# Routed window attention on one core: two regions as a pair through scores, softmax and attend

## Chip, cores and metric

The kernel runs on one NeuronCore of a Trainium2 chip. TensorE is written PE here, VectorE DVE, ScalarE ACT, GpSimd POOL, and SP is the engine that queues the value loads. The metric is the device time of one execution in microseconds (us).

## What is computed

Eight images of 56 x 56 pixels with 256 channels are group-normalized, projected to q, k and v, and cut into 7 x 7 regions of 8 x 8 pixels. Each region picks the four regions whose mean key fits its mean query best and attends to their 256 pixels, with 8 heads of 32 channels. A depthwise 3 x 3 convolution of v is added, then an output projection and the input. All of it is float32.

```python
a_r = q_r @ k_r
_, idx_r = jax.lax.top_k(a_r, TOPK)
...
attn = jnp.einsum('bhnqd,bhnkd->bhnqk', qs * SCALE, key_g)
attn = jax.nn.softmax(attn, axis=-1)
out = jnp.einsum('bhnqk,bhnkd->bhnqd', attn, val_g)
...
out = out + lepe
out = jnp.einsum('nchw,oc->nohw', out, out_w) + out_b[None, :, None, None]
```

## The kernel before

The 392 regions (8 images of 49) go through one software pipeline. A step is one row of seven regions, and step `s` has seven slots, `rc` = 0 to 6. Slot `r` = 7s + rc holds one region's attention work and a share of the row work: projections of the row one image ahead, the output projection of the row behind, taps of the convolution. Which share stands in which slot is written out by hand in each engine's block, by `rc` and by the kind of the step (`step_kind`): "first" and "last" are the first and last row of an image, "full" and "short" the rows between, and "tail" is the last image, in which nothing is left to project but q and output rows.

One region takes these steps. PE multiplies queries and gathered keys (`scores`, L1113): 8 matmuls of 32 rows by 64 columns, which the trace counts as 16 records, as float32 takes two passes. They fill columns 0 to 255 of the four score banks `s_bank`, one bank for a pair of heads. DVE takes the negated maximum in two instructions of two banks (`maximum`, L852). ACT takes four exponentials, each with its sum (`exp`, L622). PE transposes the four blocks in two turns of four transposes (`turn_probs`, L1126) into the one bank `pt_bank`, and ACT copies each turn out (`probs_t_out`, L629); the next turn waits for that copy. PE multiplies with the values (`attend`, L1140): 16 matmuls of 32 columns, 32 records. The reciprocals of the sums go their own way: DVE inverts them (`invert`, L857) and spreads them over 128 columns (`spread`, L863), PE turns them (`turn_recips`, L1150), ACT copies them out (`recips_out`, L633), DVE multiplies (`normalize_o`, L870), and POOL adds the product to the convolution's row (`take_region`, L397).

In slot `r` PE's order is: first turn of region r, `scores(r + 1)`, `attend(r - 1)`, second turn of region r, the early part of the row work, `turn_recips(r)`, the late part. The scores of region r + 1 wait until the four exponentials of region r are done, since both use the same columns. Row work (`project` L1026, `project_out` L1040, `turn_v` L1068) is written into two chunk banks in turn. A chunk must be taken out before the chunk after next is written: by ACT (`q_out`, `k_out`, `v_out`, `vt_out`) or, for output rows, by DVE (`out_half`, L840). POOL gathers the keys of each region (`gather_keys`, L386), SP loads its values from DRAM (`select_values`, L325). Every engine runs its own list strictly in order.

## Time and profile before

| | |
|---|---|
| median of 3 runs | 1749.04 us (1747.19 to 1750.9) |
| span of the profiled execution | 1746.7 us |
| busy: PE, DVE, ACT, POOL | 97%, 87%, 84%, 67% |
| chain of waits that ended last | PE 62%, ACT 18%, DVE 13% |

The profile gives the profiled execution's own time as its span, from the first to the last instruction. The median of the runs is 2.3 us above it. The page counts busy time by engine, the chain of waits goes back from the last instruction to what released each step, the groups by line give counts and mean durations, and the timeline lists instructions in order of time. A timeline row that stands for several instructions runs from the first one's start to the last one's end, and neighbouring PE rows overlap by the matmul pipeline, so that the distance between two starts is what a row costs PE.

### The profile page before, as it was taken

The numbers are of one execution on the slowest core, as the hardware profiler recorded it, in microseconds if no ns is written. First come the engines' busy times: TensorE is split into PE (matmuls) and PEld (weight loads), VectorE is DVE, ScalarE is ACT, GpSimd is POOL, SyncE is SP. The second block draws the span as 40 slices with busy tenths as digits, with TensorE's granted clock in tenths as the row PEclk, the third lists the DMA queues.
The fourth block names the chain that finished last, engine by engine and source line by source line (L and its number), as shares of the span: only waits on it lengthen the run. The fifth ranks groups of instructions, "written<-read, shape, count | busy, mean of one in ns | idle before, by whom it ended". The sixth has DMA issues, their size and how long they took to land.

```text
span 1746.7 us, 76311 instructions
## 1 busy us (share of the span) xinstructions
PE 1689.8 (97%) x26568; PEld 1365.2 (78%) x26568; DVE 1527.7 (87%) x3327; ACT 1463.2 (84%) x4793; POOL 1169.5 (67%) x2548
## 2 busy tenths in 40 slices
PE   4999999999999999999999999999999999999997
PEld 4878887877878878778778778787777887777775
DVE  6588989898998999998898998989998888899994
ACT  2488888898888888888888888888888888887875
POOL 3266666677666776776767776667766666677873
PEclk9999999999999999999999999999999999999999
DMA  5234434343434443443444443434443334466664
GB/s 201 77 96 124 131 110 139 114 148 115 137 117 133 118 145 118 124 131 118 133 130 126 126 135 116 139 109 142 125 125 102 111 106 127 134 194 202 218 208 165
DMA packets 164649, 234.61 MB, mean 134 GB/s; under 512 B 19232, under 2 KB 146912, under 8 KB 164272
## 3 DMA queue, kind: packets, MB, share of 16 engines
q1 hardware_dynamic: 141408, 129.71, 25.6%
q0 software_dynamic: 22864, 100.02, 17.3%
q8 instruction: 219, 3.59, 0.9%
q14 instruction: 158, 1.29, 0.2%
HBM read 166.80 MB, written 62.85 MB: 131 GB/s over the span
## 4 chain that ended last, share of the span: by engine, by line
PE 62%; ACT 18%; DVE 13%; issue 4%; DMA 1%; POOL 0%; SPq 0%; ACTq 0%; POOLq 0%; DVEq 0%
PE chunk_bank L1026 17%; ACT probs L622 14%; PE pt_bank L1126 13%; PE s_bank L1113 13%; PE o_bank L1140 8%; DVE neg_max L852 6%; PE chunk_bank L1040 6%; DVE lepe L742 5%; PE chunk_bank L1068 2%; ACT probs_t L629 2%; PE o_bank L1150 1%; PE s_bank L1026 1%; ACT v_stage L594 1%; PE chunk_bank L1088 1%; DMA xn<-x_dram 1%
## 5 line engine op out<-in xcount | busy, mean ns | idle before, releaser
L622 ACT ACTIVATE probs<-s_bank,neg_max 128x256 f32<-128x256 f32 x1568 | 739.6, 484 | 154.8 <-DVE neg_max L852 154.5
L852 DVE TENSOR_REDUCE neg_max<-s_bank 128x2 f32<-128x512 f32 x784 | 506.2, 686 | 129.4 <-PE s_bank L1113 127.8
L742 DVE SCALAR_TENSOR_TENSOR lepe<-v_band,taps,lepe 128x448 f32<-128x448 f32 x896 | 611.3, 728 | 0.0
L386 POOL COPY k_sel<-k_all 128x128 f32 x1568 | 419.4, 311 | 269.2 <-PE s_bank L1113 257.8
L1026 PE MATMUL chunk_bank<-xn,wqkv 128*128 128x224 f32 x2544 | 568.7, 355 | 2.5 <-DVE xn L778 2.5
L629 ACT COPY probs_t<-pt_bank 128x512 f32<-128x512 f32 x784 | 467.3, 596 | 60.3 <-PE pt_bank L1126 58.9
L1126 PE MATMUL pt_bank<-ident,probs 128*128 128x128 f32 x3136 | 492.5, 280 | 0.2
L1026 PEld LDWEIGHTS chunk_bank<-xn,wqkv 128*128 128x128 f32 x2544 | 440.8, 192 | 8.7 <-DVE xn L778 2.6
L1126 PEld LDWEIGHTS pt_bank<-ident,probs 128*128 128x128 f32 x3136 | 358.5, 141 | 53.0 <-ACT probs_t L629 0.9
L397 POOL TENSOR_TENSOR lepe<-o_norm,lepe 128x128 f32<-128x128 f32 x392 | 248.2, 633 | 154.5 <-DVE o_norm L870 153.3
L622 ACT ACTIVATION_READ_ACCUMULATOR probs<-s_bank,neg_max 128x1 f32 x1568 | 332.4, 212 | 0.0
L1140 PEld LDWEIGHTS o_bank<-probs_t,v_sel 128*32 128x32 f32 x12544 | 193.2, 109 | 153.3 <-issue 148.8
L1113 PE MATMUL s_bank<-k_sel,q_all 32*64 32x256 f32 x6272 | 270.1, 400 | 16.9 <-ACT probs L622 6.9
L1140 PE MATMUL o_bank<-probs_t,v_sel 128*32 128x64 f32 x12544 | 256.6, 222 | 2.5 <-DMA v_sel<-v_dram 2.1
L1113 PEld LDWEIGHTS s_bank<-k_sel,q_all 32*64 32x64 f32 x6272 | 91.9, 129 | 91.5 <-ACT probs L622 57.8
L408 POOL TENSOR_SCALAR lepe<-v_band,taps,btap 128x448 f32<-128x448 f32 x112 | 161.5, 1443 | 0.0
L1040 PE MATMUL chunk_bank<-lepe,wout 128*128 128x224 f32 x696 | 150.9, 353 | 1.0 <-POOL lepe L397 1.0
L446 POOL TENSOR_SCALAR xn<-xn,rstd,shift 128x448 f32<-128x448 f32 x96 | 123.1, 1283 | 12.3 <-DVE shift_sum L813 12.3
L1040 PEld LDWEIGHTS chunk_bank<-lepe,wout 128*128 128x128 f32 x696 | 123.5, 190 | 2.3 <-POOL lepe L397 1.2
L863 DVE COPY recips<-rdenom 128x128 f32<-128x128 f32 x392 | 107.9, 275 | 13.7 <-DVE rdenom L857 0.3
L633 ACT COPY recips_t<-o_bank 128x128 f32<-128x128 f32 x392 | 113.9, 291 | 0.3 <-PE o_bank L1150 0.3
L1150 PE MATMUL o_bank<-ident,recips 128*128 128x128 f32 x392 | 108.2, 276 | 4.3 <-DVE o_norm L870 3.4
(78 smaller groups left out, 1306.4 us busy)
## 6 DMA issues: line engine op xcount, KB each, us to landing
v_sel<-v_dram SPq DMA_DIRECT2D x1568, 64.0 KB
xn<-x_dram POOLq DMA_DIRECT2D x56, 448.0 KB, 5.0
v_dram<-v_stage SPq DMA_DIRECT2D x112, 224.0 KB
resid<-x_dram POOLq DMA_DIRECT2D x31, 448.0 KB, 4.4
out_dram<-resid POOLq DMA_DIRECT2D x31, 448.0 KB
spill<-lepe POOLq DMA_DIRECT2D x25, 448.0 KB, 3.7
xn<-spill POOLq DMA_DIRECT2D x25, 448.0 KB, 6.5
resid<-x_dram POOLq DMA_DIRECT2D x25, 224.0 KB, 3.3
```

The source lines that it names most:

```text
L386: last = pool.tensor_copy(k_sel[:, r % K_SLOTS, :, RT * j:RT * (j + 1)], k_all[:, b % 2, :, bass.ds(reg[j] * RT, RT)])
L397: pool.tensor_tensor(cells, o_norm[:, r % 2, :].rearrange("p (k r c) -> p k r c", k=KC, r=RS), cells, ALU.add).then_inc(o_row_done, 1)
L408: pool.tensor_scalar(in_image(lepe[:, k, n % LEPE_RING, :]), v_band[:, n % BANDS, k, 1:1 + RS, 1:1 + W], taps[:, k, MID_TAP:MID_TAP + 1], ...
L622: act.activation(probs[:, u, :], s_bank[:, u, 0:KEYS], ACT.Exp, bias=neg_max[:, r % 2, u:u + 1], accum_out=denom[:, r % 2, u:u + 1]).then_ ...
L629: act.copy(probs_t[:, r % 2, hf, :], pt_bank[:, :]).then_inc(probs_t_evac, 1)
L742: ins = dve.scalar_tensor_tensor(row, v_band[:, n % BANDS, k, t // 3:t // 3 + RS, t % 3:t % 3 + W], taps[:, k, t:t + 1], row, ALU.mult, AL ...
L852: dve.tensor_reduce(neg_max[:, r % 2, 2 * hf:2 * hf + 2], s_bank[:, 2 * hf:2 * hf + 2, 0:KEYS], AX.X, ALU.max, negate=True).then_inc(max_d ...
L1026: ins = pe.matmul(bank_of(kind, n, k)[:, cols], wqkv[:, part, col:col + P], xn[:, part, n % X_RING, cols], start=(part == 0), stop=(part = ...
L1040: ins = pe.matmul(bank_of("out", g, m)[:, cols], wout[:, part, P * m:P * (m + 1)], lepe[:, part, g % LEPE_RING, cols], start=(part == 0), ...
L1113: last = pe.matmul(s_bank[RT * k:RT * (k + 1), u, 0:KEYS], q_all[s, g % Q_RING, k, rc, :], k_sel[s, r % K_SLOTS, k, :], start=True, stop=True)
L1126: t = pe.transpose(pt_bank[:, at:at + P], probs[:, u, P * c:P * (c + 1)], ident[:])
L1140: last = pe.matmul(o_bank[HD * u:HD * (u + 1), RT * k:RT * (k + 1)], v_sel[:, r % V_SLOTS, c, HD * head:HD * (head + 1)], probs_t[:, r % 2 ...
```

## The change

The regions of an image are grouped into 24 pairs and one that stays alone (`duos`): the first region of images 0 to 6, the last region of image 7. A body `h` now holds pair `h` and the row work of two slots. Within a body:

- `scores(h)` computes both regions in one run, the second into columns 256 to 511 of the same banks. It waits until all eight exponentials of the pair before are done.
- `maximum(h, j)` reads one bank with both regions: four instructions for a pair, one after the other, of the size that they had.
- `exp(h, j)` takes the two regions of one pair of heads: eight exponentials for a pair. `turn_probs` and `probs_t_out` run four times, still through one `pt_bank`.
- `attend(h - 1)` runs both regions in one run, and `turn_recips(h - 1)` stands right behind it.
- `invert`, `spread`, `recips_out` and `normalize_o` are one instruction for a pair. They work in place in `o_norm`, and the turned reciprocals stand in columns 256 to 511 of `o_bank`.
- Row work keeps its split into an early and a late part. A body runs early part, turn 0, late part, turn 1 for its first slot, then early part, turn 2, late part, turn 3 for its second.
- `v_sel` has four slots for three, the list of chosen regions is kept for one image for two, and the small matmuls for image statistics and affinities (`side`) move from `s_bank` to `o_bank`, with their waits.

PE, in the third row of the first image. The place is the slots rc = 2 and 3, s_bank holding scores, o_bank attention and turned reciprocals, pt_bank turned probabilities, chunk_bank row work. Before, one region and the start of the next:

```order
L1113 MATMUL s_bank<-k_sel,q_all 64x256 x8
L1140 MATMUL o_bank<-probs_t,v_sel 32x64 x16
L1126 MATMUL pt_bank<-ident,probs 128x128 x4
L1026 MATMUL chunk_bank<-xn,wqkv 128x224 x2
L1150 MATMUL o_bank<-ident,recips 128x128
L1026 MATMUL chunk_bank<-xn,wqkv 128x224 x3
L1126 MATMUL pt_bank<-ident,probs 128x128 x4
L1113 MATMUL s_bank<-k_sel,q_all 64x256 x8
L1140 MATMUL o_bank<-probs_t,v_sel 32x64 x16
```

Now, the whole body with these two slots:

```order
L1182 MATMUL s_bank<-k_sel,q_all 64x256 x16
L1217 MATMUL o_bank<-probs_t,v_sel 32x64 x32
L1225 MATMUL o_bank<-ident,o_norm 128x128 x2
L1088 MATMUL chunk_bank<-xn,wqkv 128x224 x2
L1199 MATMUL pt_bank<-ident,probs 128x128 x4
L1088 MATMUL chunk_bank<-xn,wqkv 128x224 x3
L1199 MATMUL pt_bank<-ident,probs 128x128 x4
L1088 MATMUL chunk_bank<-xn,wqkv 128x224
L1102 MATMUL chunk_bank<-lepe,wout 128x224 x2
L1199 MATMUL pt_bank<-ident,probs 128x128 x4
L1102 MATMUL chunk_bank<-lepe,wout 128x224 x2
L1199 MATMUL pt_bank<-ident,probs 128x128 x4
```

The scores stand in one run of 16 for two of 8 and the attends in one run of 32 for two of 16; four turns stand between scores and scores, and the last of them is next to the scores of the next pair.

ACT, at the same slots (k_all and v_band take chunks out). Before, two regions:

```order
L629 COPY probs_t<-pt_bank 128x512
L574 ACTIVATE k_all<-chunk_bank,bqkv 128x8x7x8
L622 ACTIVATE probs,denom<-s_bank,neg_max 128x256 x2
L629 COPY probs_t<-pt_bank 128x512
L622 ACTIVATE probs,denom<-s_bank,neg_max 128x256 x2
L633 COPY recips_t<-o_bank 128x128
L629 COPY probs_t<-pt_bank 128x512
L574 ACTIVATE k_all<-chunk_bank,bqkv 128x8x7x8
L622 ACTIVATE probs,denom<-s_bank,neg_max 128x256 x2
L629 COPY probs_t<-pt_bank 128x512
L622 ACTIVATE probs,denom<-s_bank,neg_max 128x256 x2
L633 COPY recips_t<-o_bank 128x128
```

Now, from the chunk of the first slot to the last turn of the pair:

```order
L628 ACTIVATE v_band<-chunk_bank,bqkv 128x8x56
L681 COPY probs_t<-pt_bank 128x512
L671 ACTIVATE probs,denom<-s_bank,neg_max 128x256 x2
L688 COPY o_norm<-o_bank 128x256
L671 ACTIVATE probs,denom<-s_bank,neg_max 128x256 x2
L681 COPY probs_t<-pt_bank 128x512
L618 ACTIVATE k_all<-chunk_bank,bqkv 128x8x7x8
L671 ACTIVATE probs,denom<-s_bank,neg_max 128x256 x2
L681 COPY probs_t<-pt_bank 128x512
L671 ACTIVATE probs,denom<-s_bank,neg_max 128x256 x2
L681 COPY probs_t<-pt_bank 128x512
```

In a body now the last copy of the pair before stands first, the reciprocals stand between the first and the second two exponentials, the second slot's chunk stands in the middle of the eight exponentials, and the copy of turn 2 stands behind the last of them.

The core of the diff (removed functions stand in the kernel above):

```diff
-V_SLOTS = 3
+V_SLOTS = 4
...
+DUOS = list(duos())
+DUO_OF = {first + i: h for h, (first, n) in enumerate(DUOS) for i in range(n)}
+BODIES = [(h, [first + i - 1 for i in range(n) if first + i]) for h, (first, n) in enumerate(DUOS)]
+BODIES += [(len(DUOS), [ALL - 1, ALL]), (len(DUOS) + 1, list(range(ALL + 1, STEPS * NWIN)))]
...
         def side(at, n):
-            return s_bank[:, HG - 1, KEYS + at:KEYS + at + n]
+            return o_bank[:, at:at + n]
...
+            for h, slots in BODIES:
+                for r in regions_of(h + 1):
+                    gather_keys(r)
+                for i, slot in enumerate(slots):
+                    s, rc = divmod(slot, NWIN)
+                    rr, kv, xr = s % NWIN, s + KV_LEAD, s + STAT_LEAD
+                    if i == min(1, len(slots) - 1):
+                        for r in regions_of(h - 1):
+                            take_region(r)
...
+            def exp(h, j):
+                if not is_duo(h):
+                    return
+                t = turns_before(h) + j
+                act.wait_ge(max_done, t + 1)
+                if t >= 2:
+                    act.wait_ge(probs_turned, t - 1)
+                if j == 0 and h >= 2:
+                    act.wait_ge(inv_done, h - 1)
+                for i, (u, at) in enumerate(heads_of(h, j)):
+                    col = 2 * j + i
+                    act.activation(probs[:, 2 * (j % 2) + i, :], s_bank[:, u, KEYS * at:KEYS * (at + 1)], ACT.Exp,
+                                   bias=neg_max[:, h % 2, col:col + 1],
+                                   accum_out=denom[:, h % 2, col:col + 1]).then_inc(exp_done, 1)
...
+            def probs_t_out(h, j):
+                if not is_duo(h):
+                    return
+                act.wait_ge(probs_turned, turns_before(h) + j + 1)
+                if j == 0 and h:
+                    act.wait_ge(attn_done, DUOS[h][0])
+                act.copy(probs_t[:, j, :], pt_bank[:, :]).then_inc(probs_t_evac, 1)
...
+            def recips_out(h):
+                if not is_duo(h):
+                    return
+                first, n = DUOS[h]
+                act.wait_ge(recips_turned, h + 1)
+                act.copy(o_norm[:, 0:n, :].rearrange("p i c -> p (i c)"), o_bank[:, DUO * P:(DUO + n) * P]
+                         ).then_inc(recips_evac, 1)
...
+            for h, slots in BODIES[1:]:
+                if slots:
+                    chunk_out(slots[0])
+                if is_duo(h - 1):
+                    probs_t_out(h - 1, turns_of(h - 1) - 1)
+                exp(h, 0)
+                recips_out(h - 1)
+                exp(h, 1)
+                probs_t_out(h, 0)
+                for slot in slots[1:]:
+                    chunk_out(slot)
+                if is_duo(h) and turns_of(h) == 2 * DUO:
+                    exp(h, 2)
+                    probs_t_out(h, 1)
+                    exp(h, 3)
+                    probs_t_out(h, 2)
...
+            def maximum(h, j):
+                first, n = DUOS[h]
+                dve.wait_ge(scores_done, first + n)
+                scored = (s_bank[:, j, 0:n * KEYS].rearrange("p (i c) -> p i c", i=n) if n == DUO
+                          else s_bank[:, 2 * j:2 * j + 2, 0:KEYS])
+                dve.tensor_reduce(neg_max[:, h % 2, 2 * j:2 * j + 2], scored, AX.X, ALU.max, negate=True
+                                  ).then_inc(max_done, 1)
+
+            def invert(h):
+                first, n = DUOS[h]
+                dve.wait_ge(exp_done, HG * (first + n))
+                dve.reciprocal(rdenom[:, h % 2, 0:n * HG], denom[:, h % 2, 0:n * HG]).then_inc(inv_done, 1)
+
+            def spread(h):
+                n = DUOS[h][1]
+                dve.wait_ge(inv_done, h + 1)
+                if h:
+                    dve.wait_ge(o_row_done, DUOS[h][0])
+                dve.tensor_copy(o_norm[:, 0:n, :].rearrange("p i (u d) -> p i u d", u=HG),
+                                rdenom[:, h % 2, 0:n * HG].rearrange("p (u i) -> p i u", i=n).unsqueeze(3)
+                                .to_broadcast([P, n, HG, HD])).then_inc(recips_done, 1)
...
+            def normalize_o(h):
+                n = DUOS[h][1]
+                dve.wait_ge(recips_evac, h + 1)
+                o = o_norm[:, 0:n, :].rearrange("p i c -> p (i c)")
+                dve.tensor_tensor(o, o_bank[:, 0:n * P], o, ALU.mult).then_inc(o_normed, 1)
...
+            for h, slots in BODIES[1:]:
+                if is_duo(h - 1):
+                    invert(h - 1)
+                    spread(h - 1)
+                if is_duo(h):
+                    for j in range(turns_of(h)):
+                        maximum(h, j)
+                if is_duo(h - 1):
+                    normalize_o(h - 1)
...
+            def scores(h):
+                if not is_duo(h):
+                    return
+                first, n = DUOS[h]
+                if h:
+                    pe.wait_ge(exp_done, HG * first)
+                for i in range(n):
+                    r = first + i
...
+                    for u in range(HG):
+                        s = slice(HD * u, HD * (u + 1))
+                        for k in range(KC):
+                            last = pe.matmul(s_bank[RT * k:RT * (k + 1), u, KEYS * i:KEYS * (i + 1)],
+                                             q_all[s, g % Q_RING, k, rc, :], k_sel[s, r % K_SLOTS, k, :],
+                                             start=True, stop=True)
+                    last.then_inc(scores_done, 1)
+
+            def turn_probs(h, j):
+                if not is_duo(h):
+                    return
+                t = turns_before(h) + j
+                if t:
+                    pe.wait_ge(probs_t_evac, t)
...
+                pe.wait_ge(exp_done, 2 * (t + 1))
+                for i in range(2):
...
+                        at = P * (CH * i + c)
+                        ins = pe.transpose(pt_bank[:, at:at + P], probs[:, 2 * (j % 2) + i, P * c:P * (c + 1)],
+                                           ident[:])
+                ins.then_inc(probs_turned, 1)
+
+            def attend(h):
+                first, n = DUOS[h]
+                if h:
+                    pe.wait_ge(o_normed, h)
+                pe.wait_ge(probs_t_evac, turns_before(h) + turns_of(h))
+                for i in range(n):
+                    r = first + i
+                    pe.wait_ge(v_sel_in[r % V_SLOTS], 16 * TOPK * (r // V_SLOTS + 1))
+                    for k in range(KC):
+                        for c in range(CH):
+                            for u in range(HG):
...
+                    last.then_inc(attn_done, 1)
+
+            def turn_recips(h):
+                pe.wait_ge(recips_done, h + 1)
+                for i in range(DUOS[h][1]):
+                    last = pe.transpose(o_bank[:, P * (DUO + i):P * (DUO + i + 1)],
+                                        o_norm[:, i, :], ident[:])
+                last.then_inc(recips_turned, 1)
...
+            for h, slots in BODIES[1:]:
+                scores(h)
+                if is_duo(h - 1):
+                    for slot in BODIES[h - 1][1]:
+                        image_read(slot)
+                    attend(h - 1)
+                    turn_recips(h - 1)
+                turn = 0
+                for slot in slots:
+                    early_part(slot)
+                    if is_duo(h):
+                        turn_probs(h, turn)
+                    image_part(slot)
+                    late_part(slot)
+                    if is_duo(h):
+                        turn_probs(h, turn + 1)
+                    turn += 2
```

## Rows read from the trace of the kernel before

**Rows 1.** Page: busy time by engine, and the chain that ended last, by engine.

```profile
PE 1689.8 (97%) x26568; PEld 1365.2 (78%) x26568; DVE 1527.7 (87%) x3327; ACT 1463.2 (84%) x4793; POOL 1169.5 (67%) x2548
...
PE 62%; ACT 18%; DVE 13%; issue 4%; DMA 1%; POOL 0%; SPq 0%; ACTq 0%; POOLq 0%; DVEq 0%
```

**Rows 2.** Timeline, PE: start us, us, operation xcount; one region of a full row.

```profile
806.56 0.69 PE L1113 MATMUL s_bank<-k_sel,q_all 32*64 32x256 f32 x16
807.18 0.65 PE L1140 MATMUL o_bank<-probs_t,v_sel 128*32 128x64 f32 x32
807.76 0.66 PE L1126 MATMUL pt_bank<-ident,probs 128*128 128x128 f32 x4
808.26 0.92 PE L1026 MATMUL chunk_bank<-xn,wqkv 128*128 128x224 f32 x4
809.01 0.27 PE L1150 MATMUL o_bank<-ident,recips 128*128 128x128 f32 x1
809.12 1.36 PE L1026 MATMUL chunk_bank<-xn,wqkv 128*128 128x224 f32 x6
810.32 0.60 PE L1126 MATMUL pt_bank<-ident,probs 128*128 128x128 f32 x4
810.85 0.69 PE L1113 MATMUL s_bank<-k_sel,q_all 32*64 32x256 f32 x16
```

**Rows 3.** Timeline, ACT, last image: one region without a chunk evacuation.

```profile
1604.77 0.47 ACT L622 ACTIVATE probs<-s_bank,neg_max 128x256 f32<-128x256 f32 x1 [0.93 <-DVE neg_max L852]
...
1605.24 0.47 ACT L622 ACTIVATE probs<-s_bank,neg_max 128x256 f32<-128x256 f32 x1
...
1605.69 0.58 ACT L629 COPY probs_t<-pt_bank 128x512 f32<-128x512 f32 x1
1606.15 0.49 ACT L622 ACTIVATE probs<-s_bank,neg_max 128x256 f32<-128x256 f32 x1
...
1606.61 0.49 ACT L622 ACTIVATE probs<-s_bank,neg_max 128x256 f32<-128x256 f32 x1
...
1607.06 0.29 ACT L633 COPY recips_t<-o_bank 128x128 f32<-128x128 f32 x1
1607.21 0.62 ACT L629 COPY probs_t<-pt_bank 128x512 f32<-128x512 f32 x1
1608.77 0.47 ACT L622 ACTIVATE probs<-s_bank,neg_max 128x256 f32<-128x256 f32 x1 [0.93 <-DVE neg_max L852]
```

**Rows 4.** Timeline, all engines: the two maxima and the first exponential behind rows 2.

```profile
807.35 1.29 DVE L852 TENSOR_REDUCE neg_max<-s_bank 128x2 f32<-128x512 f32 x2 [0.44 <-PE s_bank L1113]
...
808.08 0.47 ACT L622 ACTIVATE probs<-s_bank,neg_max 128x256 f32<-128x256 f32 x1 [0.29 <-DVE neg_max L852]
```

**Rows 5.** Timeline, ACT: two chunk evacuations back to back, then an exponential.

```profile
490.69 0.59 ACT L594 COPY v_stage<-chunk_bank 114x512 f32<-114x512 f32 x1
491.17 0.65 ACT L574 ACTIVATE k_all<-chunk_bank,bqkv 128x448 f32<-128x448 f32 x1
491.70 0.49 ACT L622 ACTIVATE probs<-s_bank,neg_max 128x256 f32<-128x256 f32 x1
```

**Rows 6.** Groups by line: out<-in xcount | busy us, mean ns | idle before, releasers.

```profile
L742 DVE SCALAR_TENSOR_TENSOR lepe<-v_band,taps,lepe 128x448 f32<-128x448 f32 x896 | 611.3, 728 | 0.0
...
L1140 PE MATMUL o_bank<-probs_t,v_sel 128*32 128x64 f32 x12544 | 256.6, 222 | 2.5 <-DMA v_sel<-v_dram 2.1 <-ACT probs L622 0.4
...
L840 DVE SCALAR_TENSOR_TENSOR resid<-chunk_bank,bout,resid 128x448 f32<-128x448 f32 x87 | 58.9, 677 | 21.0 <-PE chunk_bank L1040 20.5
```

**Rows 7.** Waits: engine, tile, releaser: us in total, times, longest us.

```profile
PEld o_bank L1140 <- issue: 148.8, 387, 0.4
...
PEld pt_bank L1126 <- ACT probs_t L629: 0.9, 2, 0.6
```

**Rows 8.** Timeline, PE: the first and the last scores run (there are 392).

```profile
83.99 0.69 PE L1113 MATMUL s_bank<-k_sel,q_all 32*64 32x256 f32 x16 [2.13 <-POOL k_sel L386]
...
1726.29 0.69 PE L1113 MATMUL s_bank<-k_sel,q_all 32*64 32x256 f32 x16
```

More of the change, by code:

```diff
@@ L61 @@
 QUARTERS = 2 * KC
+DUO = 2
 HALF = ROW // 2
@@ L70, in is_region, with duos, is_duo, regions_of @@
     return 0 <= r < ALL
+def duos():
+    for b in range(NB):
+        alone = 0 if b < NB - 1 else NREG - 1
+        i = 0
+        while i < NREG:
+            n = 1 if i == alone else DUO
+            yield b * NREG + i, n
+            i += n
+DUOS = list(duos())
+DUO_OF = {first + i: h for h, (first, n) in enumerate(DUOS) for i in range(n)}
+BODIES = [(h, [first + i - 1 for i in range(n) if first + i]) for h, (first, n) in enumerate(DUOS)]
+BODIES += [(len(DUOS), [ALL - 1, ALL]), (len(DUOS) + 1, list(range(ALL + 1, STEPS * NWIN)))]
+def is_duo(h):
+    return 0 <= h < len(DUOS)
+def regions_of(h):
+    return list(range(DUOS[h][0], sum(DUOS[h]))) if is_duo(h) else []
+def turns_before(h):
+    return 2 * DUOS[h][0]
+def turns_of(h):
+    return 2 * DUOS[h][1]
+def heads_of(h, j):
+    if DUOS[h][1] == DUO:
+        return [(j, 0), (j, 1)]
+    return [(2 * j, 0), (2 * j + 1, 0)]
+def turn_of(h, u, i):
+    return (u, i) if DUOS[h][1] == DUO else (u // 2, u % 2)
 def step_kind(s):
@@ new lines, in turn_probs @@
+                ins.then_inc(probs_turned, 1)
[10 more added lines that the diff above has]
+                            for u in range(HG):
+                                head = HG * k + u
+                                turn, half = turn_of(h, u, i)
+                                at = P * (CH * half + c) + RT * k
+                                last = pe.matmul(o_bank[HD * u:HD * (u + 1), P * i + RT * k:P * i + RT * (k + 1)],
+                                                 v_sel[:, r % V_SLOTS, c, HD * head:HD * (head + 1)],
+                                                 probs_t[:, turn, at:at + RT], start=(c == 0), stop=(c == CH - 1))
+                    last.then_inc(attn_done, 1)
@@ L1175, in _, with early_part @@
                     group_vars(1)
+            scores(0)
+            project("q", 1, 0, 0, QUARTERS)
+            turn_probs(0, 0)
+            project("q", 1, 1, 0, QUARTERS)
+            turn_probs(0, 1)
             pe.wait_ge(aff_taken, 1)
             pe.wait_ge(var_eps, 2)
-            scores(0)
-            project("q", 1, 0, 0, QUARTERS)
-            project("q", 1, 1, 0, QUARTERS)
-            for s in range(STEPS):
+            def early_part(slot):
+                s, rc = divmod(slot, NWIN)
@@ new lines, in late_part @@
+            def late_part(slot):
+                s, rc = divmod(slot, NWIN)
+                xr, kv, qn = s + STAT_LEAD, s + KV_LEAD, s + Q_LEAD
+                kind, late = step_kind(s), late_rows(s)
+                if kind == "tail":
+                    if rc < 3 and late:
+                        project_late(late[rc], 2, 4)
+                    elif rc in (3, 4):
+                        project_out(s - 1, rc - 3, 2, 4)
+                    elif rc >= 5:
+                        project("q", qn, rc - 5, 2, 4)
+                        if late[3:]:
+                            project_late(late[rc - 2], 2, 4)
+                elif rc == 0:
+                    if kind == "first":
+                        region_means(kv // NWIN, 0, 1)
+                    elif kind == "full":
+                        project("v", kv, 1, 0, 1)
+                    else:
+                        project("v", kv, 0, 2, 4)
+                elif rc == 1:
+                    if kind == "first":
+                        project("v", kv, 1, 0, 2)
+                    elif kind == "full":
+                        project("k", kv, 0, 0, 2)
+                    else:
+                        project("v", kv, 1, 2, 4)
+                elif rc == 2:
+                    if kind == "first":
+                        project("k", kv, 0, 0, 3)
+                    elif kind == "full":
+                        project("k", kv, 1, 0, 3)
+                    elif kind == "short":
+                        project("k", kv, 0, 2, 4)
+                    else:
+                        turn_v(kv, 0)
+                elif rc == 3:
+                    if kind == "first":
+                        project("k", kv, 1, 1, 3)
+                    elif kind == "full":
+                        project_out(s - 1, 0, 2, 4)
+                    else:
+                        project("k", kv, 1, 2, 4)
+                elif rc == 4:
+                    if kind == "first":
+                        project("q", qn, 0, 2, 4)
+                    elif kind == "last":
+                        project_out(s - 1, 0, 2, 4)
+                    else:
+                        turn_v(kv, 0)
+                elif rc == 5:
+                    if kind == "first":
+                        turn_v(kv, 0)
+                    else:
+                        project("q", qn, 0, 2, 4)
+                else:
+                    project("q", qn, 1, 2, 4)
@@ new lines, in _ @@
+            for h, slots in BODIES[1:]:
[6 more added lines that the diff above has]
+                turn = 0
+                for slot in slots:
+                    early_part(slot)
[6 more added lines that the diff above has]
+                    turn += 2
```

506 lines of the change are left out of this document (174 added, 332 removed).

## The prediction

> **What bounds the kernel now.** I read the page first. PE is busy for 97% of the span, DVE 87%, ACT 84%, and 62% of the chain that ended last runs over PE [rows 1]. Busy PE is not yet bound PE, so the timelines come next. 392 scores runs go from 83.99 to 1726.29 us [rows 8]: 391 regions in 1642.3 us, 4.20 us each, and 104 us of head and tail around them that the change leaves nearly alone.
>
> In a full row PE has no gap [rows 2]: scores 0.62 (start to start), attend 0.58, four transposes 0.50, four projection records 0.75, turned reciprocals 0.11, six records 1.20, four transposes 0.53. The sum is the whole distance of 4.29 to the next scores. One projection record costs 0.19, one transpose 0.11. In the last image, with less row work, the region takes 4.00 [rows 3], first row to last,, and there a loop between engines sets it: scores 0.69 to the end of their last record, 0.10 until DVE starts, 0.645 for the first maximum, 0.085 until ACT starts [rows 2, 4], then four exponentials and one copy (0.47 + 0.45 + 0.46 + 0.46), and about 0.6 from the last exponential's start to the next scores. So PE sets most regions, at 4.2 to 4.3, and a loop PE-DVE-ACT-PE stands right below it at 4.0.
>
> **What pairing saves on PE.** Second scores behind the first need no new start: 256 columns against the 224 of a projection record make 0.19 x 256/224 = 0.215 a pass, two passes 0.43, where a run of its own costs 0.62 [rows 2]. A second attend adds about 0.45 (bounds 0.43, its 0.65 less a record's 0.22 [rows 6], and 0.58). The four transposes behind an attend cost 0.50 against 0.43 at 0.11 each, and that is paid once for two. In all some 0.45 of PE time per pair. On the 192 pairs that is 86 us, if PE alone decided. Each of these starts shows as a gap: 148.8 us before 387 attends, 0.38 each, in which the weight loads wait for nothing that the profile names [rows 7]. The Trainium skill, page "TensorEngine Tiling (Array Packing)", section Key Properties, says that changing the tiling mode drains TensorE; by that rule alone the change would give the whole 86 us. The gap of 0.38 fits the rule.
>
> **What pairing does to the loop.** A pair now goes through one loop, and I add it up from the first scores record, S.
> 1. Scores of two regions end at 0.69 + 0.43 = 1.12 (at most 1.31, if the second is a full run). With 0.10 + 0.645 + 0.085 the first exponential starts at S + 1.95 [rows 2, 4].
> 2. ACT then has two exponentials 0.92, the reciprocals' copy, two exponentials 0.92. The copy of 128 columns costs 0.15 to the next start [rows 3]; for 256 I take 0.25 (0.15 to 0.30, double). The first copy of probabilities starts at S + 4.03, if turn 0 is ready.
> 3. Copy 0.48, as the v_stage copy of its size takes, the second slot's chunk 0.53 [rows 5], two exponentials 0.91: second copy at S + 5.95.
> 4. Copy 0.46, two exponentials 0.91: third copy at S + 7.32.
> 5. Here is the new wait. Turn 3 needs the last exponentials and also the third copy, since there is one pt_bank, and it stands before the next scores in PE's list. The copy ends 0.6 later, 0.06 passes to PE, four transposes that start on an idle array cost 0.50 [rows 2] (807.76 to 808.26), and the change to scores 0.09 (the last 0.53 against 0.44). The next S is at 8.56.
>
> Two regions cost 8.40 now on average. So the loop of a pair is longer than what it replaces, before anything goes wrong in it, and PE's 0.45 is spent waiting. Before, the turn that stood ahead of scores had its bank free long since; and the start of a region, 0.69 + 0.83 in which ACT has no exponentials, was covered by the copies and chunks of the other half.
>
> **What delays it further.** PE reaches the first early part at S + 1.05 (scores) + 1.03 (attend) + 0.27 (two turned reciprocals) = 2.35. Turn 0 ends 0.60 after its start, so ACT's copy can start at 3.0 + E0, E0 being the first slot's early part. Eight records (1.52; slots 0 and 4 of a full row) make that 4.52: 0.5 late. Six records or four transposes and four records are 0.1 to 0.2 late. Where slots 4 and 5 form a pair, the v transposes of slot 5 need a chunk bank that DVE's out_half frees. That stood early; now it stands behind four maxima (2.58) and the product, so it ends near S + 4.2 + two taps 1.46 + 0.68 = 6.3 [rows 4, 6], and turn 2 comes 0.36 later. Where the second slot has two chunks (slot 6), ACT's loop grows by 0.5. Seven pairs of two full rows, one row starting even and one odd: 0.5, 0, 0.86, 0 and 0.33, 0.14, 0.67, or 0.36 a pair; in short rows 0.2, in first and last rows 0.25. I take 0.32 for images 0 to 6.
>
> In the last image most second slots have no chunk: 8.56 - 0.38 = 8.2, with 8.13 now. A lone region: 1.52 + 0.92 + 0.25 + 0.92 + 0.66 + 0.59 = 4.85.
>
> **Sum.** 168 pairs x 8.88 = 1492; 24 x 8.2 = 197; 7 lone regions x 4.85 = 34; together 1723 for the 1642 of now: +81. DVE saves a reciprocal, a spread and a product per pair; it has slack there and I cost this at nothing. POOL's two gathers stand right behind the scores with 6 us until they are needed, v_sel has four slots, SP's list hardly moves: nothing. On the profiled execution 1746.7 + 81 = 1828, and 2.3 above it the median: about **1830**.
>
> **Rivals.**
> - *PE decides, faster.* If turn 3 and the third copy were off the path (because the copy overlaps more than I think), the pair would fall to PE's sum, 8.40 - 0.45, with the loop's delays partly left: 1749 - 86 = 1663, or up to 1710. For it: PE has no gap in full rows [rows 2]. Against: the two waits on one bank stand in the code, and each duration is from a row. The page's rule on draining gives this time. 0.08.
> - *It balances.* The loop closes at 8.40, with no delays: 0.45 shorter than I add up. That would take the shortest value of each bound and no late turn 0. 1745 to 1753. 0.04.
> - *DVE becomes the bound, slower still.* Four maxima 2.58, product at most 0.65 (a maximum reads twice as much), reciprocal and spread about 0.8, and 2.2 of row work per slot (16 taps of 0.728 and six others, by seven) make 8.3 to 8.4 of a pair in full rows [rows 4, 6]. It decides where row work ends later than 1 us after the pair's last exponential, since maxima stand behind it. Two slots with seven taps (5.1) come within 0.3 of that. 0.4 more on 120 pairs: 1878. 0.06.
>
> **Numbers.** My forecast has 0.82: 1830, with its own range of 1780 to 1880, from the recip copy and the second scores (-0.1 to +0.24 a pair, -20 to +46) and delays from half to one and a half of 0.32 (27 us each way). The range of 1770 to 1885 adds a little of the balance and the DVE case and leaves out the fast one. 0.2%, 3.5 us, is about what a measurement tells from no change. Faster 0.09, same 0.03, slower 0.88.
>
> **What would show it.** Right: two scores starts 8.5 to 9 us apart in full rows; PE idle before the first transposes of a turn, put down to probs_t's copy, where now that wait is 0.9 us in all [rows 7]; ACT's wait for neg_max about 1.4 us a pair; PE busy near 90% with the scores run near 1.1 and the attend run near 1.1. Wrong: scores 8.0 apart and PE without gaps (first rival), or maxima that start later than 0.1 after the scores' end (third). If the turned copies overlap the wait of turn 3, step 5 is wrong.

## The result and the profile after

The changed kernel takes 1866.24 us (1863.92 to 1867.43, 4 runs) where the kernel before takes 1748.32 beside it: 1.0673 times as long, with an interval of 1.0658 to 1.0689. The prediction said 1830 in a range of 1770 to 1885, slower: sign and range hold, and the loss of 118 us was forecast as 81.

The page of the changed kernel, busy time, instruction queue and chain; [rows 1] are those of before:

```profile
PE 1702.8 (91%) x26568; PEld 1359.0 (73%) x26568; DVE 1452.8 (78%) x2751; ACT 1454.0 (78%) x4601; POOL 1053.1 (57%) x2548
...
q8 instruction: 214, 3.51, 0.8%
...
PE 54%; ACT 26%; DVE 10%; issue 8%; DMA 1%; SPq 0%; POOL 0%; ACTq 0%; POOLq 0%; DVEq 0%
```

DVE, ACT and POOL have less to do, and PE is idle for 9% of the span where it was for 3%. The chain has moved from PE (62% before) to ACT (18% to 26%). The waits of the changed kernel say for what (us in total, times, longest):

```profile
DVE neg_max L914 <- PE s_bank L1182: 285.9, 193, 6.1
ACT probs L671 <- DVE neg_max L914: 245.6, 199, 2.8
PEld pt_bank L1199 <- ACT probs_t L681: 244.1, 494, 2.0
PEld o_bank L1217 <- issue: 97.4, 218, 2.8
...
PE o_bank L1217 <- issue: 17.7, 20, 2.7
```

The third row was 0.9 us in all before [rows 7]. The fourth fell from 148.8 us in 387 places [rows 7] to 97.4 in 218, since a pair has one attend run. The fifth, a PE that waits inside an attend for nothing that the profile names, has no match of any size before; it comes back below.

One pair in a short row, PE's timeline of the changed kernel, to be held against [rows 2]:

```profile
665.62 1.12 PE L1182 MATMUL s_bank<-k_sel,q_all 32*64 32x256 f32 x32
666.67 1.10 PE L1217 MATMUL o_bank<-probs_t,v_sel 128*32 128x64 f32 x64
667.70 0.44 PE L1225 MATMUL o_bank<-ident,o_norm 128*128 128x128 f32 x2
667.98 0.92 PE L1088 MATMUL chunk_bank<-xn,wqkv 128*128 128x224 f32 x4
668.74 0.63 PE L1199 MATMUL pt_bank<-ident,probs 128*128 128x128 f32 x4
669.21 0.92 PE L1088 MATMUL chunk_bank<-xn,wqkv 128*128 128x224 f32 x4
670.31 0.66 PE L1199 MATMUL pt_bank<-ident,probs 128*128 128x128 f32 x4 [0.18 <-ACT probs_t L681]
670.80 0.92 PE L1088 MATMUL chunk_bank<-xn,wqkv 128*128 128x224 f32 x4
672.24 0.66 PE L1199 MATMUL pt_bank<-ident,probs 128*128 128x128 f32 x4 [0.52 <-ACT probs_t L681]
672.73 0.92 PE L1088 MATMUL chunk_bank<-xn,wqkv 128*128 128x224 f32 x4
673.63 0.65 PE L1199 MATMUL pt_bank<-ident,probs 128*128 128x128 f32 x4
674.22 0.47 PE L1182 MATMUL s_bank<-k_sel,q_all 32*64 32x256 f32 x8
```

And ACT's in the same pair, the first exponential and the copies of turns 0, 1 and 2:

```profile
667.57 0.47 ACT L671 ACTIVATE probs<-s_bank,neg_max 128x256 f32<-128x256 f32 x1 [1.26 <-DVE neg_max L914]
...
669.65 0.61 ACT L681 COPY probs_t<-pt_bank 128x512 f32<-128x512 f32 x1
...
671.60 0.59 ACT L681 COPY probs_t<-pt_bank 128x512 f32<-128x512 f32 x1
...
672.97 0.61 ACT L681 COPY probs_t<-pt_bank 128x512 f32<-128x512 f32 x1
```

From the first scores record, S = 665.62, these stand at 1.95, 4.03, 5.98 and 7.35, and the next scores at 8.60. The prediction had 1.95, 4.03, 5.95, 7.32 and 8.56. The scores run is 1.05 from start to start and the attend run 1.03, as forecast. The loop is there, step by step.

To see what is more than the loop, I sorted the distances between scores runs by kind of row and by slots, and took the shortest of each kind as its floor, summed over all distances of that kind. Over 198 such distances of the changed kernel the floors sum to 1716.2 us and the distances to 1754.6, so 38.4 us lie above the floor. Before, the same count over 390 regions gives 1625.3 and 12.7.

A part of the 38.4 looks like this (PE's timeline):

```profile
1322.97 1.12 PE L1182 MATMUL s_bank<-k_sel,q_all 32*64 32x256 f32 x32
1324.02 1.08 PE L1217 MATMUL o_bank<-probs_t,v_sel 128*32 128x64 f32 x58
1327.07 0.36 PE L1217 MATMUL o_bank<-probs_t,v_sel 128*32 128x64 f32 x6 [1.97 <-issue]
1327.35 0.69 PE L1225 MATMUL o_bank<-ident,o_norm 128*128 128x128 f32 x2
1327.84 1.70 PE L1088 MATMUL chunk_bank<-xn,wqkv 128*128 128x224 f32 x4
```

and by stretches (us, busy time of each engine, granted clock, DMA share, GB/s):

```profile
1325.10:1327.07 1.97, 0.01 (x1) 0.00 (x1) 1.58 (x3) 0.84 (x4) 1.41 (x5) 1.00 0.24 68
1327.07:1331.00 3.93, 3.93 (x20) 3.48 (x19) 2.52 (x5) 1.87 (x6) 2.00 (x3) 0.57 0.59 186
1331.00:1340.00 9.00, 7.33 (x128) 5.66 (x127) 5.09 (x11) 6.65 (x22) 3.69 (x12) 1.00 0.12 36
```

PE stops for 1.97 us in the middle of an attend. After the stop the granted clock is 0.57 for 3.93 us, most of it at the lower of the two levels (1.2 of 2.4 GHz), and four records take 1.70 where they took 0.92.

In the changed kernel PE stands still for over 0.25 us at 30 places for which the profile names no releaser, 25.1 us in all; before, at none. At 28 of them, with 24.2 us, the stop ends 2.2 to 2.9 us after one 16 KB packet of the instruction queue began (here at 1324.72), and such packets come 8.6 us apart in the median. All 28 lie in an attend, in the turned reciprocals behind it or in the early part right behind those. From here on "stops" are these 28. There are 214 such packets for 53,136 loads and matmuls, about 248 to a packet. Scores and attend in a row are 192 loads and matmuls in 2.1 us.

Two other long waits inside a run are for something else: 1.79 us for ACT's copy, in the first row of the first image, and one for a value load, in the last image:

```profile
PE o_bank L1217 <- DMA v_sel<-v_dram: 2.8, 1, 2.8
```

(The expectations below count between two records of one line and name 27 or 28 with 27 us. Counted so, the trace has 26 with 25.7 us, these two waits among them.) The granted clock fell behind this wait too, to 0.50 from 1734 to 1736. It did not fall behind the longest stop, 2.71 us up to 1762.29:

```profile
1762.00:1764.00 2.00, 1.71 (x18) 1.57 (x18) 0.58 (x2) 0.99 (x4) 0.07 (x1) 1.00 0.88 304
```

The distances with a stop in them hold 31.3 of the 38.4 us above the floor, the one with the value load 4.2.

The theory then: the loop sets the floor, and PE's instructions run out where scores and attend stand together. The rivals: PE's own work, ACT's total time, or DVE.

### The profile page after: what moved, and what is told of

It reads as the page before. It is cut to its first block, busy times and chain, and to the rows that moved or that the text cites. A ratio compares the mean times of both kernels' runs of the same rounds, so it can differ in the third digit from the quotient of the medians.

```text
span 1862.1 us, 73643 instructions
## 1 busy us (share of the span) xinstructions
PE 1702.8 (91%) x26568; PEld 1359.0 (73%) x26568; DVE 1452.8 (78%) x2751; ACT 1454.0 (78%) x4601; POOL 1053.1 (57%) x2548
## 4 chain that ended last, share of the span: by engine, by line
PE 54%; ACT 26%; DVE 10%; issue 8%; DMA 1%; SPq 0%; POOL 0%; ACTq 0%; POOLq 0%; DVEq 0%
ACT probs L671 16%; PE pt_bank L1199 16%; PE s_bank L1182 11%; PE chunk_bank L1088 11%; ACT probs_t L681 7%; DVE neg_max L914 6%; PE o_bank L1217 5%; PE chunk_bank L1102 5%; DVE lepe L801 2%; PE o_bank L1225 2%; PE chunk_bank L1130 1%; ACT o_norm L688 1%; PE chunk_bank L1115 1%; ACT v_band L628 1%; PE s_bank L1088 1%
## 5 line engine op out<-in xcount | busy, mean ns | idle before, releaser
L671 ACT ACTIVATE probs<-s_bank,neg_max 128x256 f32<-128x256 f32 x1568 | 741.6, 489 | 246.8 <-DVE neg_max L914 245.6
L429 POOL COPY k_sel<-k_all 128x128 f32 x1568 | 391.3, 296 | 620.2 <-PE s_bank L1182 572.2
L681 ACT COPY probs_t<-pt_bank 128x512 f32<-128x512 f32 x784 | 471.5, 601 | 59.5 <-PE pt_bank L1199 55.3
L441 POOL TENSOR_TENSOR lepe<-o_norm,lepe 128x128 f32<-128x128 f32 x392 | 269.6, 707 | 104.6 <-DVE o_norm L935 102.9
L1217 PEld LDWEIGHTS o_bank<-probs_t,v_sel 128*32 128x32 f32 x12544 | 186.8, 110 | 100.8 <-issue 97.4
L1217 PE MATMUL o_bank<-probs_t,v_sel 128*32 128x64 f32 x12544 | 222.0, 221 | 21.3 <-issue 17.7
L1182 PE MATMUL s_bank<-k_sel,q_all 32*64 32x256 f32 x6272 | 220.4, 387 | 2.0 <-POOL k_sel L429 2.0
L1182 PEld LDWEIGHTS s_bank<-k_sel,q_all 32*64 32x64 f32 x6272 | 115.1, 131 | 50.1 <-issue 33.4
L452 POOL TENSOR_SCALAR lepe<-v_band,taps,btap 128x448 f32<-128x448 f32 x112 | 101.3, 905 | 0.0
L935 DVE TENSOR_TENSOR o_norm<-o_bank,o_norm 128x256 f32<-128x256 f32 (+1 forms) x200 | 82.2, 411 | 18.8 <-ACT o_norm L688 18.5
L490 POOL TENSOR_SCALAR xn<-xn,rstd,shift 128x448 f32<-128x448 f32 x96 | 92.7, 966 | 0.0
L1225 PE MATMUL o_bank<-ident,o_norm 128*128 128x128 f32 x392 | 87.2, 302 | 3.0 <-issue 3.0
L688 ACT COPY o_norm<-o_bank 128x256 f32<-128x256 f32 (+1 forms) x200 | 73.0, 365 | 19.8 <-PE o_bank L1225 19.7
```

Of the source, the lines that this page charges most:

```text
L429: last = pool.tensor_copy(k_sel[:, r % K_SLOTS, :, RT * j:RT * (j + 1)], k_all[:, b % 2, :, bass.ds(reg[j] * RT, RT)])
L441: pool.tensor_tensor(cells, o_norm[:, r - DUOS[h][0], :].rearrange("p (k r c) -> p k r c", k=KC, r=RS), cells, ALU.add).then_inc(o_row_don ...
L671: act.activation(probs[:, 2 * (j % 2) + i, :], s_bank[:, u, KEYS * at:KEYS * (at + 1)], ACT.Exp, bias=neg_max[:, h % 2, col:col + 1], accu ...
L681: act.copy(probs_t[:, j, :], pt_bank[:, :]).then_inc(probs_t_evac, 1)
L1182: last = pe.matmul(s_bank[RT * k:RT * (k + 1), u, KEYS * i:KEYS * (i + 1)], q_all[s, g % Q_RING, k, rc, :], k_sel[s, r % K_SLOTS, k, :], s ...
L1217: last = pe.matmul(o_bank[HD * u:HD * (u + 1), P * i + RT * k:P * i + RT * (k + 1)], v_sel[:, r % V_SLOTS, c, HD * head:HD * (head + 1)], ...
```

## Experiments

All runs were compared with the kernel before on the same chip (1747.2 to 1747.3 there). "Floor" and "above it" are the two sums from above.

**Half of turn 2's copy left out.**

```diff
-                act.copy(probs_t[:, j, :], pt_bank[:, :]).then_inc(probs_t_evac, 1)
+                n = 256 if j == 2 and h > 1 else 512
+                act.copy(probs_t[:, j, 0:n], pt_bank[:, 0:n]).then_inc(probs_t_evac, 1)
```

> Leaves out half of the copy of turn 2: 256 of 512 columns of pt_bank are copied to probs_t, so the attends of that pair of heads read old values for one region. A copy of 512 columns takes 0.60 us in the changed kernel's profile, one of 256 columns 0.37. Loop theory (turn 3 waits for this copy, and the next scores stand behind turn 3): 0.23 us less in each of 192 pairs, 44 us, 1822 us. If PE or DVE sets the pair, nothing: 1866 us.

Measured: 1842.03, ratio 1.0532 (1.0514 to 1.0549), 24 us less. The copy is on the path, but only half of the expected gain came. The floor of a short pair fell from 8.60 to 8.40, and PE's timeline shows why no more:

```profile
667.76 0.66 PE L1200 MATMUL pt_bank<-ident,probs 128*128 128x128 f32 x4 [0.52 <-ACT probs_t L682]
668.26 0.92 PE L1089 MATMUL chunk_bank<-xn,wqkv 128*128 128x224 f32 x4
669.02 0.60 PE L1200 MATMUL pt_bank<-ident,probs 128*128 128x128 f32 x4
```

Turn 3 now follows PE's own four records without a gap. Where six records stand there, pairs (1,2), the floor stayed at 8.85. And what lies above the floor grew by 6 us.

**Half of turn 3's copy left out** (the same edit with `j == 3`).

> The same half copy, but of turn 3, whose copy runs beside the next scores and maxima. It leaves out the same amount of work. Loop theory: this copy ends before ACT's next exponentials are due, so nothing changes, 1866 us within 4. If ACT's total work set the pair, it would give what the other one gives: 1822 us.

Measured: 1864.16, ratio 1.0658 (1.0640 to 1.0675): no change. The time came back as a longer wait of ACT for the maximum, 245.6 us before the edit:

```profile
ACT probs L671 <- DVE neg_max L915: 288.5, 200, 2.8
```

ACT's copies took 40 us less, and it waited 43 us more. ACT's total time is not the bound.

**The first slot's early part between scores and attend**, with the reciprocals' copy behind four exponentials.

```diff
                 exp(h, 0)
+                exp(h, 1)
                 recips_out(h - 1)
-                exp(h, 1)
...
                 scores(h)
+                if is_duo(h):
+                    early_part(slots[0])
...
-                    early_part(slot)
+                    if turn or not is_duo(h):
+                        early_part(slot)
```

> The first slot's early row work stands between the scores and the attend of a body in place of behind the attend, and ACT copies the reciprocals behind the first four exponentials in place of the first two. PE reaches turn 0 at the same time, so the loop is the same. In the changed kernel PE stops 27 times inside runs for 27 us in all, each stop ending 2.2 to 2.9 us after a fetch of 16 KB of instructions began. Theory that scores and attend in one stretch (192 instructions in 2.1 us) eat the instructions faster than they are fetched: at most a third of the stops are left, 20 to 35 us less, 1831 to 1846 us. Theory that the fetches are late for other reasons (traffic, slow packets): as many stops, 1860 to 1870 us.

Measured: 1887.04, ratio 1.0800 (1.0782 to 1.0818), 21 us more, where less was expected. The stops did fall, to 6 with 5.5 us, and what lies above the floor from 38.4 to 13.5. But the floor rose by 43. The later copy makes the product late, and with it everything behind it on DVE. DVE's wait for that copy was 18.5 us in 23 places in the changed kernel, and PE's wait for out_half was 4.4 us in all. They became:

```profile
DVE o_norm L935 <- ACT o_norm L688: 127.8, 200, 1.8
...
PE chunk_bank L1130 <- DVE resid L899: 17.2, 14, 1.2
```

Pairs (4,5) of short rows went from 9.25 to 10.30.

**Turn 3 behind the next scores.** The last turn of a pair goes behind the scores of the next, up to two quarters of early work between it and the attend, and the rest of that early work behind turn 0. As in the run before, ACT copies the reciprocals behind four exponentials. Nothing is left out.

```diff
                 exp(h, 0)
+                exp(h, 1)
                 recips_out(h - 1)
-                exp(h, 1)
...
             for h, slots in BODIES[1:]:
                 scores(h)
+                ahead, behind = early_in_two(slots[0])
+                if is_duo(h - 1):
+                    turn_probs(h - 1, turns_of(h - 1) - 1)
+                for fn, args in ahead:
+                    fn(*args)
...
                     if is_duo(h):
                         turn_probs(h, turn)
+                    if not turn:
+                        for fn, args in behind:
+                            fn(*args)
...
-                    if is_duo(h):
+                    if is_duo(h) and turn + 1 < turns_of(h) - 1:
                         turn_probs(h, turn + 1)
```

> Turn 3 of a pair stands behind the scores of the next pair, followed by up to two quarters of row work, then the attend; the reciprocals are copied behind the first four exponentials, and the rest of the early part stands behind turn 0. All of the computation is there. Loop theory: the third copy and the turn leave the path from the last exponential to the next scores (1.24 becomes about 0.6), the copy of turn 3 enters it with 0.3, and turn 0 no longer waits behind long early parts; 7.9 to 8.2 us a pair, with PE's own sum near 8.0 as the limit: 1680 to 1725 us, below both kernels. If DVE were the bound (8.3 to 8.4 in full rows and its maxima late): not below 1790 us.

Measured: 1805.68, ratio 1.0329 (1.0312 to 1.0346): half of the loss is gone. The waits of this kernel:

```profile
ACT probs_t L682 <- PE pt_bank L1200: 222.5, 215, 2.3
...
PEld pt_bank L1200 <- ACT probs_t L682: 139.2, 231, 2.0
PE chunk_bank L1131 <- DVE resid L900: 14.8, 14, 1.1
...
ACT probs L672 <- DVE neg_max L915: 16.1, 16, 2.8
```

ACT's wait for the maximum, 245.6 us, is 16.1. A good part of it has changed its name: ACT's wait for the turns went from 55.3 to 222.5, so that the two together are 62 us less, about what the kernel gained. The floor fell to 1674, the stops to 2 with 2.3 us. The time is still 80 us above the range that I expected; pairs (5,6) at 9.02 and (4,5) at 9.53, which now wait for chunk copies and for out_half, are a part of that. What the moved turn gave alone, without the two smaller moves, no run tells.

**Half of DVE's outer taps left out.**

```diff
-                if not is_row(n):
+                if not is_row(n) or 4 <= i < 12:
```

> The changed kernel, with 8 of the 16 outer taps of every row left out on DVE (a part of the depthwise convolution is not computed): 8 x 0.74 = 5.9 us of DVE work less a row, about 330 us less in all. Theory of the loop: the chain of a pair (scores, maximum, exp, copies) has no tap in it, so only the places where a tap stands ahead of an instruction that PE waits for gain: the turn of v behind the half of the output in some 35 pairs, by 0.2 to 0.6 us each; 1845 to 1866 us. Rival, DVE is the bound (it is busy 78% of the span, and the maxima wait in its order behind the taps): the pairs shorten by 0.4 us or more in at least 120 places, 1815 us or less.

Measured: 1859.03, ratio 1.0639 (1.0621 to 1.0656), 7 us less, with DVE busy for 283 us less. DVE is not the bound. Only pairs (4,5) gained, 9.25 to 9.02.

**Half of the second region's attend left out**, to test the stops by number of instructions alone, with nothing moved.

```diff
-                        for c in range(CH):
+                        for c in range(CH if i == 0 else 1):
...
```

> The changed kernel, with half of the attend of the second region of a pair left out (the second 128 of its 256 keys are not summed), so that 32 of 128 instructions go from the attend, and scores and attend together come to 160 instead of 192 instructions in 1.8 us. Theory that PE runs out of instructions where it takes them faster than one 16 KB packet comes in 2.2 to 2.9 us: the stops inside a run of one line, 28 with 27.3 us in all in the changed kernel, fall to under 12 us; with them and with 0.26 us less of PE work a pair where PE leads (turn 0), 1815 to 1845 us. Rival, the stops have nothing to do with how many instructions PE takes (another queue holds the packet up): 20 to 35 us of stops stay.

Measured: 1821.28, ratio 1.0421 (1.0403 to 1.0438), 45 us less. The wait inside the attend, 17.7 us in 20 places in the changed kernel, is now:

```profile
PE o_bank L1217 <- issue: 0.7, 1, 0.7
```

And this one is the first record of the last attend, where the changed kernel has the same 0.72 us. Of the 28 stops none is left. Above the floor lie 6.3 us instead of 38.4, 4.0 of them in one distance with a late value load, while the floor fell by only 9. So about 32 of the 45 us were the stops and what they bring with them, and the number of instructions in a row decides whether they come.

**Chunk copies behind turn 1, then out_half ahead of its taps.** Both build on the kernel with turn 3 behind the scores.

```diff
...
                     exp(h, 2)
                     probs_t_out(h, 1)
+                    for slot in slots[1:]:
+                        chunk_out(slot, held)
                     exp(h, 3)
```

> The run with turn 3 behind the next scores (x4), with one edit on ACT: in the pairs whose second slot is 1 or 2, the chunk copy of the second slot goes from ahead of the exps of turn 2 to behind the copy of turn 1, and in those whose second slot is 6 the second of its two chunk copies does. Theory: in those pairs PE still waits at turn 2 for the copy of turn 1 (0.27 us in pairs (1,2), 0.98 us in pairs (5,6)), since the chunk copies stand ahead of it; without them 21 pairs (5,6) go from 9.02 to 8.2-8.4, 21 pairs (1,2) from 8.66 to 8.3-8.4, 12 pairs (0,1) and 12 pairs (2,3) of short steps gain nothing to 0.3: 22 to 32 us less than x4's 1805.7, so 1774 to 1784 us. Rival, the copy only moves the wait to the chunk bank that the next projection needs or to the next turn: 1798 to 1810 us.

Measured: 1778.27, ratio 1.0171 (1.0154 to 1.0188), 27 us less, as expected; pairs (5,6) went from 9.02 to 8.37.

```diff
+                        elif kind == "short":
+                            out_half(s - 1, 0)
                         outer_tap(now, 8)
...
-                            out_half(s - 1, 0)
+                            if kind != "short":
+                                out_half(s - 1, 0)
```

> x6 with one more edit, on DVE: in slot 4 of the short steps the output half stands ahead of the two taps and not behind them. Theory: in pairs (4,5) PE waits 1.05 us for that half before the second turn of v (it holds the chunk bank); 12 pairs go from 9.53 to 8.4-8.6: 11 to 13 us less than x6. Rival, the half is late because the product stands ahead of it, and turn 2 then waits for ACT's copy instead: 0 to 4 us less than x6.

Measured: 1773.38, ratio 1.0155 (1.0137 to 1.0173), 5 us less, where the single times of the two kernels overlap. Between theory and rival: PE's 1.05 us for out_half went, but ACT's copy was next, and pairs (4,5) of short rows stopped at 9.01, after 9.53.

**Each chunk copy where its reader allows it, then the taps of the lone region.**

```diff
+MID = {("full", 2), ("short", 5)}
+BEHIND = {("full", 1), ("short", 1), ("short", 2), ("last", 1), ("short", 3), ("full", 6), ("short", 6),
+          ("tail", 6), ("tail", 0), ("first", 5), ("full", 0), ("short", 0)}
...
                     exp(h, 2)
+                    run_copies(mid)
                     probs_t_out(h, 1)
+                    run_copies(behind)
```

> x7 with the chunk copies of a pair's second slot placed by what waits for them: behind the copy of turn 1 also in pairs (2,3) of short steps, (0,1) of last steps, (6,0), (4,5) of first steps and (5,6) and (6,0) of the tail; between the exps of turn 2 and the copy of turn 1 in pairs (1,2) and in (4,5) of short steps. Theory: PE's waits for ACT's probs_t copies, 148 us in x7, are what is left of the loop, and each place gives back what PE stands still there: 12 x 0.3-0.6 in (2,3), 21 x 0.25 in (1,2), 12 x 0.25 in (4,5) short, 7 x 0.8 in (0,1) last, some 6 in the tail and the first steps: 20 to 30 us, 1744 to 1754 us. Rival, PE has its own work there by now and the waits only change places: 1766 us or more.

Measured: 1747.38, ratio 1.0003 (0.9988 to 1.0018), level with the kernel before. One place missed: pairs (1,2) of full rows rose from 8.57 to 8.69 in the mean.

```diff
...
                     for j in range(turns_of(h)):
                         maximum(h, j)
+                        if behind_lone and j == 1:
+                            spread(h - 1)
+                if lone:
+                    for slot in slots:
+                        outer_tap(slot // NWIN + TAP_LEAD, 13)
+                        outer_tap(slot // NWIN + TAP_LEAD, 14)
...
```

> x9 with one more edit, on DVE, at the lone region of each image: two of the three taps of its slot go ahead of the product (where DVE stands idle for 1.66 us), and in the pair behind it the spread of the reciprocals goes behind the first two maxima. Theory: the pair behind a lone region takes 9.5 us because its maxima start 0.6 us after its scores, behind three taps and a spread, and PE stands 1.26 us at turn 0; seven such pairs go to 8.3 to 8.5: 7 to 9 us less than x9. Rival, the spread is then late for the turn of the reciprocals, or the product for the next attend: 0 to 3 us less than x9, or slower.

Measured: 1741.78 (12 runs), ratio 0.9961 (0.9946 to 0.9975): 5.6 us less, between theory and rival, and faster than both kernels, by 0.4% and by 7%, with pairs in it and nothing left out. Its busy line:

```profile
PE 1669.1 (96%) x26568; PEld 1361.9 (78%) x26568; DVE 1459.2 (84%) x2751; ACT 1433.1 (82%) x4601; POOL 1048.5 (60%) x2548
```

None of the 28 stops is left in it. Inside attends PE still has three waits of over 0.25 us, for value loads and all in the last image, and behind two of them the granted clock fell to 0.50 as well:

```profile
PE o_bank L1233 <- DMA v_sel<-v_dram: 6.8, 3, 2.7
```

Parts of PE's timeline of slots 3 and 4 of a full row in this kernel:

```profile
397.41 1.12 PE L1198 MATMUL s_bank<-k_sel,q_all 32*64 32x256 f32 x32
398.46 0.66 PE L1215 MATMUL pt_bank<-ident,probs 128*128 128x128 f32 x4
398.96 0.54 PE L1104 MATMUL chunk_bank<-xn,wqkv 128*128 128x224 f32 x2
399.34 0.54 PE L1118 MATMUL chunk_bank<-lepe,wout 128*128 128x224 f32 x2
399.84 1.10 PE L1233 MATMUL o_bank<-probs_t,v_sel 128*32 128x64 f32 x64
...
404.67 0.60 PE L1215 MATMUL pt_bank<-ident,probs 128*128 128x128 f32 x4
405.11 0.60 PE L1146 MATMUL chunk_bank<-ident,v_band 128*114 128x128 f32 x4
405.64 1.12 PE L1198 MATMUL s_bank<-k_sel,q_all 32*64 32x256 f32 x32
```

No row of this pair has a wait, and it takes 8.23. The same two slots took 4.23 + 4.29 = 8.52 before, with the same row work and without a gap either. This is what pairing is worth on PE in this pair and in this order, with nothing else deciding: 0.29. Pairs (2,3), (0,1) and (6,0) of full rows, also without a wait, give 0.25, 0.28 and 0.38.

## Why the prediction held, and where it was too low

- **What bounds the kernel.** Right. PE stood just above a loop between the engines, and once the loop is opened (the last run) PE sets most pairs again.
- **The loop of a pair, steps 1 to 5.** Right to 0.04 us in the pair shown. Step 5, turn 3 that waits for the third copy ahead of the next scores, was named as the new wait. Shortening the copy of turn 2 helps and that of turn 3 does not, and moving turn 3, with two smaller moves, gave 60 us.
- **The delays.** Their places were right: pairs (5,6) have a floor of 9.22 where 8.56 + 0.67 = 9.23 was worked out, pairs (0,1) of full rows 9.05 for 9.06, the tail 8.07 for 8.2. Pairs (4,5), 9.25 for 9.42, came a little earlier. The forecast of 1723 us for all pairs compares with floors of 1716.2 for 198 distances and 5.2 for the one of the lone first region: the loop and its delays were sized to within 2 us. So close a sum is partly luck, since errors of single kinds cancel: pairs (2,3) of last rows have a floor of 9.54, where 8.81 was taken for first and last rows.
- **The sum failed at what it left out.** The term "delays" held only waits of one engine for another. It had none for PE standing without instructions: 24.2 us of stops, with a low clock behind one of them. The distances with a stop in them lie 31.3 us above their floors, most of the miss of 36 us. I took the single scores and attends of before, 96 loads and matmuls in 1.2 us [rows 2], to double without a new cost; at 192 in 2.1 us they do not. SP's value loads were put at nothing too, and one late load accounts for 4.2 us, low clock included.
- **What pairing saves on PE.** The two main terms fit: both scores cost 1.05 from start to start, as 0.62 + 0.43, and both attends 1.03, as 0.58 + 0.45. The whole came out smaller where a run shows it, 0.29 for 0.45, in the order of the last run. There the attend follows projection records, and the last two of these take 0.50 to its start, where two cost 0.38 [rows 2]. It made no difference to the forecast, since the loop had eaten it. But no run came near the first rival's 1663 us; 192 x 0.29 is 56 us, not 86. The drain of which the Trainium skill, page "TensorEngine Tiling (Array Packing)", section Key Properties, speaks fits the fall of the waits ahead of attends, 148.8 to 97.4 us, of which 74.0 are 193 waits of the old 0.38 and the rest mostly the stops. The runs cannot tell how much of the 0.29 is due to it.
- **Rivals.** DVE as the bound fell with the halved taps, ACT's total time with the short copy of turn 3. PE as the bound of the changed kernel is contradicted by its 244 us of waits for probs_t.

What stays open: of the stops I showed that they go with the number of instructions in a row, twice by moving work between (28 to 6 and to 2) and once by leaving instructions out (28 to none). That the packet of the instruction queue is what they wait for is read from its timing alone; no run changed the packet.

## What to carry to other kernels

When two units of work are merged to save starts, add up the loop that the merged unit runs through before counting the saving. With one buffer between two engines, n copies in a row stand on that loop, and the last reader of the buffer must not stand ahead of the instruction that starts the next unit. Here the merged form paid only after that reader had moved behind the next scores and each small copy had gone to where somebody was waiting anyway: 125 us between the same pairs in two orders.

## What the hardware showed that was not expected

- A long run of small matmuls can outrun its own instructions, as the timing of the packets suggests. 192 loads and matmuls in 2.1 us brought 28 stops of up to 2.7 us; 160 in 1.9 us brought none, and 96 in 1.2 us none. The trace has one 16 KB packet for every 248 loads and matmuls, and the stops end 2.2 to 2.9 us after a packet began. The Trainium skill, page "Advanced Engine Details and Errata", section ISA Cache, gives 16 KB and 256 instructions for a line of that cache. The packet's size agrees, and 248 is near the 256.
- A stop can cost more than its length: after 1.97 us without work the granted clock stood at 0.57 for 3.93 us, where it had been 1.00. It did not fall after every stop; behind one of 2.71 us it stayed at 1.00.
